# A state-space scan with a quantised gate: GpSimd's tables, two small steps, a copy and an order of sums moved

**Trace summary.** The page is one execution under the profiler, slowest core; times in us unless marked ns, Lnnn a source line. Parts: engine busy times, 40 slices in busy tenths (PEclk is TensorE's granted clock), DMA queues, the critical chain, the costliest instruction groups (busy, mean ns, idle before and its releaser), DMA issues.

```text
span 59.9 us, 1219 instructions; the slowest of 8 cores (58.2 to 59.9 us)
## 1 busy us (share of the span) xinstructions
PE 52.2 (87%) x312; PEld 36.9 (62%) x312; DVE 46.7 (78%) x84; ACT 41.5 (69%) x76; POOL 42.6 (71%) x39
## 2 busy tenths in 40 slices
PE   0994499999999999899999999969999899879910
PEld 0672377888888774244373444258897799676900
DVE  2047997368577399999998999899899999995560
ACT  0911291254977899999999999997997999705000
POOL 2999600000096999999999999999999999990000
PEclk9999965799999999999999999999999999999999
DMA  0586992000001556555500555555100000000003
GB/s 0 133 120 182 279 334 114 0 0 0 0 5 62 190 192 203 192 192 189 190 14 14 192 192 193 192 190 193 62 0 0 11 0 0 0 0 0 5 0 88
DMA packets 5526, 5.87 MB, mean 98 GB/s; under 512 B 528, under 2 KB 5008, under 8 KB 5520
## 3 DMA queue, kind: packets, MB, share of 16 engines
q1 hardware_dynamic: 5232, 5.72, 29.9%
q10 hardware_dynamic: 288, 0.08, 0.6%
HBM read 1.74 MB, written 0.13 MB: 31 GB/s over the span
## 4 chain that ended last, share of the span: by engine, by line
PE 32%; ACT 22%; DVE 16%; issue 15%; POOLq 4%; DMA 4%; POOL 1%; DVEq 1%; ACTq 0%
ACT decay L440 13%; DVE hs L679 9%; PE ps L773 8%; ACT ps L459 5%; POOLq L94 4%; DMA xt<-x_seq 4%; PE ps L796 3%; PE ps L811 3%; PE ps L768 2%; DVE ps L584 2%; DVE xn L562 2%; PE ps L919 2%; PE ps L1005 2%; PE ps L1020 1%; PE ps L802 1%
## 5 line engine op out<-in xcount | busy, mean ns | idle before, releaser
L679 DVE TENSOR_TENSOR_SCAN hs<-ps,dbu 128x512 f32<-128x512 f32 x16 | 18.5, 1205 | 0.5 <-DVE dbu L671 0.3
L372 POOL TENSOR_TENSOR dbu<-dtu,b_all 128x1024 f32<-128x1024 f32 x7 | 16.3, 2358 | 0.0
L876 PE MATMUL ps<-hs,lead_b 128*8 128x256 f32 x64 | 14.3, 379 | 0.2 <-DVE hs L653 0.2
L459 ACT ACTIVATE ps<-dts,aneg 128x510 f32<-128x510 f32 x16 | 10.7, 681 | 0.0
L876 PEld LDWEIGHTS ps<-hs,lead_b 128*8 128x8 f32 x64 | 5.5, 90 | 8.4 <-issue 1.0
L653 DVE TENSOR_TENSOR hs<-decay,ps 128x1024 f32<-128x1024 f32 (+1 forms) x9 | 9.4, 1102 | 0.1
L440 ACT ACTIVATE decay<-ps,aexp 128x512 f32<-128x512 f32 x16 | 9.4, 737 | 0.2 <-PE ps L742 0.2
L381 POOL TENSOR_TENSOR hs<-hs,c_all 128x1024 f32<-128x1024 f32 x4 | 9.3, 2374 | 0.0
L352 POOL TENSOR_TENSOR wsum<-wf_s,wmg 128x512 f32<-128x512 f32 x1 | 1.0, 1047 | 9.4 <-DVE wmg L581 9.4
L919 PE MATMUL ps<-ident,hs 128*128 128x128 f32 x48 | 6.0, 274 | 0.6 <-POOL hs L386 0.6
L919 PEld LDWEIGHTS ps<-ident,hs 128*128 128x128 f32 x48 | 5.3, 140 | 0.9 <-issue 0.8
(11 more groups left out here) (146 smaller groups left out, 97.7 us busy)
## 6 DMA issues: line engine op xcount, KB each, us to landing
b_all<-b_rows SPq DMA_DIRECT2D x16, 128.0 KB
c_all<-c_rows SPq DMA_DIRECT2D x14, 128.0 KB
wd_s<-wd SPq DMA_DIRECT2D x1, 528.0 KB, 4.6
xt<-x_seq SPq DMA_DIRECT2D x2, 128.0 KB, 2.2
wf_s<-wf SPq DMA_DIRECT2D x1, 256.0 KB, 2.9
wp_s<-wp SPq DMA_DIRECT2D x1, 256.0 KB, 5.3
wz_s<-wz SPq DMA_DIRECT2D x1, 256.0 KB, 5.5
win_s<-w_in SPq DMA_DIRECT2D x1, 128.0 KB, 3.7
```

The costliest lines, as they stand in the source:

```text
L372: pool.tensor_tensor(dbu[:, n, :, :], dtu[:, :, :].unsqueeze(1).broadcast_to([P, 2, NH, T]), b_all[:, n, :].unsqueeze(2).broadcast_to([P, ...
L459: act.activation(halves(ps[:, bank, :])[:, :, 1:T], dts[:, :, 1:T], ACT.Exp, scale=aneg[:, n:n + 1]).then_inc(s_da, 1)
L679: v.tensor_tensor_scan(flat(hs[:, n, :, :]), ps[:, decay_bank(n), :], flat(dbu[:, n, :, :]), 0.0, ALU.mult, ALU.add).then_inc(s_scan, 1)
L876: mm = pe.matmul(ps[0:GROUP, STATE[g], 0:DI], lead_b[:, a, n * GROUP:(n + 1) * GROUP], weighed[:, n, a * DI:(a + 1) * DI], start=(n % GROU ...
```

**Old kernel.**

- time, median of 2 runs: 61.9 us (61.89 to 61.91)
- time of the profiled execution: 62.04 us
- its span on the slowest core, 6: 59.9 us
- busy: TensorE, VectorE, ScalarE, GpSimd: 87%, 78%, 69%, 71%

**Task.**

```python
xn = layernorm(x)                                  # x: (4, 512, 128)
# branch 1: a selective scan, 256 channels, 16 states
x_in, z = split(xn @ W_in)
u  = silu(causal_conv(x_in, conv_w) + conv_b)      # 4 taps
B, C = split(u @ W_x)
dt = softplus(u @ W_dt + b_dt)
A  = -exp(A_log)
h_t = exp(dt_t * A) * h_(t-1) + (dt_t * u_t) * B_t
y_t = sum over the 16 states of h_t * C_t
s  = ((y + u * D) * silu(z)) @ W_out
# branch 2: two layers with block-quantised operands (blocks of 32 share an exponent, 3 bits)
g  = silu(q(gelu(q(xn) @ q(w_fc).T + b_fc)) @ q(w_proj).T + b_proj)
out = x + s * g
```

**Patch.** GpSimd waits for the whole layer norm, then writes the diagonals of D, the two tables of blocks and the zeros of mgT and hmgT, which it wrote ahead of the layer norm. One more filling product runs on TensorE before the first turn. The steps that make `first` (2 columns) and `aneg` (16 columns) go from GpSimd to VectorE. The copy of hmgT (16x256) goes from VectorE, behind scan 5, to ScalarE, behind the decay of state 6. The product of state 14 is added to the turned sum ahead of that of state 12 (number POOL_TURNED of GpSimd's), which closes the sum instead.

```diff
--- before.py
+++ after.py
@@ -27,7 +27,7 @@
 COPIES = P // NS
 PORT = 4
 
-FILL = (10, 1, 3)
+FILL = (10, 2, 3)
 GROUP = NS // 2
 DTB = DI + NS
 
@@ -333,18 +333,17 @@
                                pattern=[[-1, P]], channel_multiplier=1).then_inc(s_later, 1)
 
 
-            for tile, value in ((block_of, 1.0), (block_off, -1.0)):
-                pool.tensor_scalar(blocks(tile[:, :]), spread(ident[:, 0:NS]), value, None, ALU.mult).then_inc(s_block, 1)
-
-            pool.memset(mgT[:, :], 0.0).then_inc(s_clear, 1)
-            pool.memset(hmgT[:, :], 0.0).then_inc(s_clear, 1)
-
-
+            pool.wait_ge(s_xn, 2 * TB)
             pool.wait_ge(s_ident, 1)
             pool.wait_ge(ld_cols, 16)
             for j in range(NH):
                 pool.tensor_tensor(diag_d[:, j, :], ident[:, :], d_skip[:, j:j + 1].broadcast_to([P, P]),
                                    ALU.mult).then_inc(s_diag_d, 1)
+            for tile, value in ((block_of, 1.0), (block_off, -1.0)):
+                pool.tensor_scalar(blocks(tile[:, :]), spread(ident[:, 0:NS]), value, None, ALU.mult).then_inc(s_block, 1)
+
+            pool.memset(mgT[:, :], 0.0).then_inc(s_clear, 1)
+            pool.memset(hmgT[:, :], 0.0).then_inc(s_clear, 1)
 
 
             pool.wait_ge(ld_wf, 16)
@@ -352,14 +351,9 @@
             pool.tensor_tensor(blocks(wsum[:, :]), blocks(wf[:, :]), spread(wmg[:, :]), ALU.add).then_inc(s_wsum, 1)
             pool.wait_ge(s_wsum, 1)
             pool.tensor_tensor(blocks(wq[:, :]), blocks(wsum[:, :]), spread(wmg[:, :]), ALU.subtract).then_inc(s_wq, 1)
-
             pool.wait_ge(s_dts, NH)
-            pool.tensor_scalar(first[:, :], dts[:, :, 0], -1.0, None, ALU.mult).then_inc(s_first, 1)
             pool.wait_ge(s_xc_own, NH)
             pool.tensor_tensor(dtu[:, :, :], dts[:, :, :], xc[:, :, own], ALU.mult).then_inc(s_dtu_own, 1)
-
-            pool.wait_ge(s_aexp, 1)
-            pool.tensor_scalar(aneg[:, :], aexp[:, :], -1.0, None, ALU.mult).then_inc(s_aneg, 1)
             pool.wait_ge(s_dtu_own, 1)
             for n in range(2):
                 pool.wait_ge(ld_b[n], 16)
@@ -504,6 +498,10 @@
                     scale(SCALED_ACT[n])
                 if n == LEFT_B_ACT:
                     leave(1)
+
+                    act.wait_ge(p_hmgT, 1)
+                    act.wait_ge(s_clear, 2)
+                    act.activation(hmgT[0:HID // QB, :], hmgT_ps, ACT.Copy).then_inc(s_hmgT, 1)
                 if n in C_ACT:
                     copy_c(C_ACT[n])
                 if n == WP_ACT:
@@ -630,6 +628,10 @@
             rounder(wpm, wpmg[:, :]).then_inc(s_wpmg, 1)
 
 
+            v.wait_ge(s_dts, NH)
+            v.tensor_scalar(first[:, :], dts[:, :, 0], -1.0, None, ALU.mult).then_inc(s_first, 1)
+
+
             v.wait_ge(p_xcT, 1)
             v.wait_ge(s_dts_lead, 1)
             v.tensor_tensor(ps[:, DTU, :], ps[:, XC_T, :], flat(dts_lead[:, :, :]), ALU.mult).then_inc(s_dtuT, 1)
@@ -639,6 +641,9 @@
                 lead = v.tensor_copy(lead_b[:, a, :].rearrange("p (g c) -> p g c", g=2)[:, :, ::GROUP + 1],
                                      ps[:, DT_LEAD[a], DI:DTB].rearrange("p (g c) -> p g c", g=2))
             lead.then_inc(s_lead_b, 1)
+
+            v.wait_ge(s_aexp, 1)
+            v.tensor_scalar(aneg[:, :], aexp[:, :], -1.0, None, ALU.mult).then_inc(s_aneg, 1)
 
             v.wait_ge(p_wqT, 1)
             v.tensor_copy(wqT[:, 0, :], ps[:, W_FC_T, 0:HID // 2].bitcast(BF16)).then_inc(s_wqT[0], 1)
@@ -698,11 +703,6 @@
                     link(power(ham))
                     linked()
                     rounder(ham, hmg[:, :]).then_inc(s_hmg, 1)
-                if n == HID_DVE + 1:
-
-                    v.wait_ge(p_hmgT, 1)
-                    v.wait_ge(s_clear, 2)
-                    v.tensor_copy(hmgT[0:HID // QB, :], hmgT_ps).then_inc(s_hmgT, 1)
                 if n in WEIGH_OUT:
                     weigh_out(WEIGH_OUT[n])
 
@@ -994,10 +994,11 @@
                     mm = pe.matmul(dst, hqT[:, c, a * P:(a + 1) * P], wqT[:, 1, c * P:(c + 1) * P], start=False,
                                    stop=(c == KC - 1), skip_group_check=True)
             mm.then_inc(p_proj, 1)
-            for n in POOL_STATES[PROJ_PE:POOL_TURNED]:
+            for n in POOL_STATES[PROJ_PE:POOL_TURNED - 1]:
                 add(n)
-            pe.wait_ge(s_hc, len(OWN_STATES) - 1)
-            add_turned(hs[:, LAST - 1, :, :], False, True)
+            add(LAST - 1)
+            pe.wait_ge(s_hc_pool, POOL_TURNED)
+            add_turned(hs[:, POOL_STATES[POOL_TURNED - 1], :, :], False, True)
 
 
             for j in range(NH):
```

**Outcome.** Change in run time: -2.3%.

| | before | after |
|---|---|---|
| time, median | 61.78 us (61.52 to 62.20, 10 runs) | 60.38 us (60.08 to 60.71, 11 runs) |
| ratio to before, 95% interval | | 0.977 (0.974 to 0.981) |
| the profiled execution | 62.04 us | 60.44 us |
| spans of its cores | 58.2 to 58.5 us, one of 59.9 us | 57.6 to 58.2 us |

The change takes 1.4 us off, 2.3%, with an interval of 1.9 to 2.6%: a gain, but not clear of the 2% that was forecast. The time follows the slowest core, so spans are read core by core. First the page of after, core 2: busy times, then the slices and the granted clock.

What follows compares the result with a forecast made beforehand. Bound by the layer norm, TensorE, ScalarE chain to about 21 us, then GpSimd: 0.7 + 0.5 + 0.1 = 1.3 us, plus 1.5 on the slowest core, 61.9 - 2.8 = 59.1; with allowance 59.5 us, between 58.8 and 60.8.

Steps and rivals of the forecast that it cites:

- the 2% that was forecast: Whole kernel: faster by over 2% at 0.86, within 2% at 0.11, slower at 0.03.
- this term (up to 1.5 us on the slowest core): TensorE on the slowest core: a gap shorter by 0.7 us and one more filling product keep its clock up.
- The 0.7 us ahead of the first turn: Layer norm on VectorE: no longer held by GpSimd's table writing, so its chain comes 0.7 us earlier on every core.
- GpSimd was to end 0.5 us earlier: Before GpSimd's long product series: two steps of 0.23 and 0.25 us go, with about 0.05 us of waiting.
- The order of products 14 and 12: Turned sum: at most 0.1 us gained, because the sum still waits for GpSimd's last product.
- The copy on ScalarE: Small copy moved from VectorE: fits into a wait of ScalarE and costs nothing.
- The two small steps held by GpSimd's products: Slower case on VectorE: steps delay the weighing ScalarE's decays wait for, clock still drops; about 63.2 us, slower at 0.03.
- the prediction's own sum, 59.1 us: Whole kernel: 1.3 us on every core plus 1.5 us on the slowest, 2.8 us off 61.9 us.
- allowed 0.5 us for VectorE's scans ending nearly with GpSimd's series: Allowance: half a microsecond of the gain eaten by VectorE, making 59.5 us likeliest.

**Why the prediction was right on the way and the range, and where its steps missed.**

The change took the kernel from 61.78 to 60.38 us, 1.4 us less. The forecast was faster, 59.5 us from 61.9, which is 2.4 us less, with 58.8 to 60.8 as the range. The way and the range held; the gain was overrated by 1 us.

**The main cause: TensorE's clock stays up on the slowest core.** In the profiled execution of before the slowest core took 59.9 us and the others 58.2 to 58.5. Its granted clock, by stretches of 3 us from 6 us on (columns: stretch, TensorE's busy time, granted clock, DMA share, GB/s):

```profile
core 6: us, PE busy (x), PEclk, DMA share, GB/s
...
6.00:9.00 3.00, 2.15 (x9) 0.80 1.01 304
9.00:12.00 3.00, 3.00 (x12) 0.63 0.14 55
12.00:15.00 3.00, 3.00 (x15) 1.00 0.00 0
```

0.63 is a mixture of the two levels, 1.2 and 2.4 GHz. TensorE had been idle for 1.37 us ahead of the first turn, the longest such gap of the eight cores; the others had 0.47 to 1.03 us and a mean clock of 0.991 or more. In the execution after, no gap there is over 0.64 us. The Trainium skill, page "TensorE: Matmul & The Clock Gate", section "What's actually happening", says that the throttled state is the default and that activity releases it; the trace agrees, as the clock fell behind the longest gap and came back with TensorE busy throughout 9 to 12 us.

A late core of 59.5 to 60.2 us stood in 21 of 23 runs of before on one chip (54 of 184 cores), so it belongs to the time, though it was another core from run to run. Each of two parts of the change nearly removes it. The second filling product alone, in the kernel before, gave 60.54 us against 61.77: 1.23 us less, and no late core in 80. With the tables moved and the rest of the change, but one filling product, a late core came once in 32, in a run of 61.46 us; the three other runs took 60.0 to 60.1 us. With two filling products and the tables ahead as before it never came (80 cores, 60.71 us).

That it is the clock is read from the one profiled core with a dip. Of the 54 late cores only four are listed with a mean clock of 0.971 or 0.972 and the others with 1.0; they are taken to be the same by their spans, which is not shown. The listed mean does not rule it out: in the profiled execution of before, cores 1 and 5 are listed with 1.000, and their first turn took 0.66 us where the other six have 0.41.

The prediction had this term (up to 1.5 us on the slowest core), and it holds, at 1.23 us. It named a gap shorter by 0.7 us and one more filling product together, and either would mostly have done. How long a gap the clock bears is not shown.

**The 0.7 us ahead of the first turn was to come on every core; this step failed.** VectorE is held by GpSimd: the two normalising steps took 0.69 to 1.31 us beside the tables and the clearing steps, ending at 6.39 to 6.41 us, and take 0.60 us with the tables behind. The Trainium skill, page "SBUF — State Buffer", section "Who interferes with whom", says that a `tensor_scalar` of VectorE in a two-port mode and GpSimd exclude each other on a shared pair of ports for whole instructions; the trace agrees in that the two steps, begun at 5.09 us on core 6, ended only at 6.40 us, behind GpSimd's last clearing step (5.95 to 6.26 us). What the prediction missed is that this end at 6.40 us also hid when the input lands. Over the eight cores the statistics start at 3.42 to 4.03 us before and 3.43 to 4.09 us after. Now every core starts its turn 2.42 or 2.43 us behind them: an early core gains 0.7 us, a late one 0.04 us, and the time is that of the latest of eight. With the tables put ahead again the kernel took 60.71 us, against 60.35 us with them behind on the same chip (a kernel that else differs only in the order of products 14 and 12): about 0.36 us, not 0.7. Core 3 of before (statistics at 4.03, normalising steps 0.69 us) had it already; the prediction read core 6 and took it for all.

**GpSimd was to end 0.5 us earlier; it was 0.22 us.** The lengths of first and aneg (0.23 and 0.25 us) were added up. But dtu had started 0.19 us behind first, and aneg ran while the first dbu would have waited for dtu anyway: that wait is now seen, 0.20 us. With the two steps put back on GpSimd the first dbu started 1.90 us behind the end of dts, without them 1.68 us.

**The order of products 14 and 12 was to give at most 0.1 us** and gives 0.04: put back, GpSimd's end to yg is 1.77 us instead of 1.73. **The copy on ScalarE was to cost nothing**, and cost nothing that reached the end: it took 0.37 us ahead of a step that had waited 0.36 us for TensorE before, and GpSimd's series, which runs through to the tail, took 33.04 to 33.09 us as before. **The two small steps held by GpSimd's products**, which was to make the kernel slower (63.2 us, a figure for which the prediction gives no sum), did not come: they took 0.17 and 0.18 us on VectorE.

**What no step of the prediction had: a wait of 0.37 us at one place in VectorE's program, which the change moved onto the critical path.** From GpSimd's last product to yg it was 1.41 us before and 1.73 after, on all cores, while nothing that yg waits for came later. Putting the copy back on VectorE brought 1.36 us, and putting the two small steps back on GpSimd also 1.36 us; each lengthens or shortens VectorE's program. The wait did not vanish but moved. Count a wait and a step in the kernel's text as one place each. The change makes VectorE's program one place longer (two waits and two steps in, two waits and a copy out). With the copy back it is four places longer than before, with the small steps back three shorter. Then:

| VectorE's program against before | where the 0.37 us stand | what reaches the end |
|---|---|---|
| 3 places shorter | ahead of prod (idle 1.20 us, after has 0.83) | end 0.34 us later behind yg |
| as before | at the second half of yg (the pair takes 0.83 us, elsewhere 0.75) | nothing seen: 2.49 to 2.51 us from yg to the end, as after |
| 1 longer (after) | ahead of yg (from its TensorE product's end at 53.30 to 53.77) | yg 0.37 us later |
| 4 longer | ahead of the two steps in front of yg (idle 0.54 us, elsewhere 0.17) | 0.03 to 0.11 us behind yg |

The text of VectorE's tail has these eight places in a row: first half of the pair ahead of yg, its second half, the wait for TensorE, first half of yg, its second half, two waits, first half of prod. Numbered 0 to 7, the late step is 7, 4, 3 and 0 in the four kernels, with programs 3 shorter, as before, 1 longer and 4 longer: the sum of the two numbers is 4 each time. So the wait stays at one place of the program and the steps slide over it. Counted in the traces among VectorE's own instructions, waits included, the late step is the 188th on every core of the four kernels.

The traces also show what lies at this place. Among the DMA packets are some of the kind "instruction", and in the tail there is one of 8192 bytes. On core 0 it starts at 55.94, 54.80, 54.24 and 52.98 us in the four kernels, in the order of the table, while the late step starts at 55.00, 54.13, 53.59 and 52.31: the packet moves with the step, over 3 us of the tail. It lies between 0.62 and 0.69 us behind the late step on 57 of the 64 cores of all eight profiled kernels, and 0.89 to 0.95 us behind it on the other seven. In stretches of half a microsecond it is the only traffic there, 16 GB/s. First as before, then with the copy back on VectorE:

```profile
core 0: us, DVE busy (x), PEclk, DMA share, GB/s
54.20:54.70 0.50, 0.35 (x1) 1.00 0.00 0
54.70:55.20 0.50, 0.00 (x0) 1.00 0.05 16
...
core 0: us, DVE busy (x), PEclk, DMA share, GB/s
52.40:52.90 0.50, 0.50 (x2) 1.00 0.00 0
52.90:53.40 0.50, 0.48 (x2) 1.00 0.04 16
```

The same stands 128 instructions earlier, at VectorE's 60th, which the change does not move. On core 0 of before this small step comes 0.51 us behind the one ahead of it, where the same line later in the program comes 0.10 us behind (14.93 to 15.03):

```profile
14.11 0.18 DVE L578 TENSOR_SCALAR ps<-ps 128x16 int32<-128x16 int32 x1 [0.51 <-DVE ps L584]
...
14.50 0.43 DVE L584 TENSOR_REDUCE ps<-xn 128x8 f32<-128x256 f32 x1
15.03 0.17 DVE L578 TENSOR_SCALAR ps<-ps 128x8 int32<-128x8 int32 x1
```

An instruction packet of 8192 bytes follows it at 14.79 us. So, as these two places read, VectorE's instructions come in blocks of 128, 8192 bytes each, and the wait stands where VectorE enters a new block. The packet starts behind the late step, so it is not what that step waited for; what VectorE does in the 0.37 us at the border is not shown. The Trainium skill, page "Runtime: NRT & Kernel Launch", section "Instruction fetch mechanics", says that an engine's instructions are fetched in blocks and that crossing a block's border is mostly hidden. The traces agree on the blocks; the crossing was hidden where the step under it waited anyway or nothing hung on it, and cost 0.37 us where yg stood on it.

The sum, with what was measured: 1.23 us from the clock, 0.36 from the tables, 0.22 from GpSimd, less 0.32 for the tail (0.37 of the wait less the order's 0.04), makes about 1.5 us, and 1.40 us was measured. Without the wait at yg the time would be near 60.0 us, as an estimate. Of the prediction's own sum, 59.1 us, the clock fell short by 0.27 us, the tables by 0.34 and GpSimd by 0.28, and the wait added 0.37. The prediction had allowed 0.5 us for VectorE's scans ending nearly with GpSimd's series; that is not what came. That its range still held the result is in part luck: the allowance covered a wait of another kind.

**What to carry to other kernels.**

Where the time is that of the slowest of eight cores, look for a term on each of them: a gain ahead of a wait that hides when the inputs land goes to the early cores, and the time sees only what the latest core gains. One cheap filling product in an idle gap of TensorE took 1.23 us off by itself, by keeping single cores from running late; count late cores over many runs, as one profiled execution may show none. And when two opposite edits both mend a wait, the wait hangs on the place in the program and not on either step: lay the timelines of all the kernels side by side, look where it went, count the instructions up to it, and look for an instruction packet behind it.

**What the runs showed of the hardware that was not expected.**

- A wait of about 0.37 us at one place in VectorE's instruction stream, its 188th instruction, on all eight cores and in every kernel, over which the steps slide as the program gets longer or shorter by one, three or four places. A packet of 8192 bytes of instructions starts 0.62 to 0.69 us behind it on most cores (0.89 to 0.95 on the others), and the same pair stands 128 instructions earlier. It costs 0.37 us or nothing, by what the step under it was waiting for.
- The landing of the first input differs by 0.6 us between cores of one execution (statistics start at 3.42 to 4.03 us before, 3.43 to 4.09 after).
- A `tensor_scalar` of VectorE held by GpSimd's steps ended behind them at 6.40 us, but two small ones (2 and 16 columns), one issued 0.10 us ahead of a GpSimd product and one in the 0.20 us between two, took 0.17 and 0.18 us.
